# Graph network, four layers on one core: layer-1 rows kept in edge order, with a node-to-last-edge map made by one-hot matmuls

### What does this kernel compute?

```python
def gat_layer(x, W, attn_l, attn_r, bias, src, dst, num_nodes):
    H, D = attn_l.shape
    feat = (x @ W).reshape(num_nodes, H, D)
    el = jnp.sum(feat * attn_l[None], axis=-1)
    er = jnp.sum(feat * attn_r[None], axis=-1)
    e = jax.nn.leaky_relu(el[src] + er[dst], NEG_SLOPE)
    ...                                  # softmax over the edges of one dst: alpha
    msg = feat[src] * alpha[:, :, None]
    rst = jax.ops.segment_sum(msg, dst, num_segments=num_nodes)
    return rst + bias.reshape(1, H, D)
h = gat_layer(x, W1, al1, ar1, b1, src, dst, N_NODES)   # 4 heads x 16
h = jax.nn.elu(h.reshape(N_NODES, -1))
h = gat_layer(h, W2, al2, ar2, b2, src, dst, N_NODES)   # 1 head x 128
...
x = _layernorm(x + layer1(x)); x = _layernorm(x + layer2(x)); ...
```

### Which lines change?

The scatter of stage b and the table `hidden_t` go. Stage b stores its rows in edge order (`hidden_e`, one plain DMA per tile), followed by 128 copies of the constant row. Stage c gathers from `hidden_e` by a new index, HID: the place of the last edge into the node `src`, or one of the constant rows if there is none.

That index is made in stage a, in steps put ahead of each tile's own (`extra`). A histogram over `dst`, split into 256 low and 196 high values, is summed in PSUM by one-hot matmuls of bfloat16 (steps 0 to 16, three edge tiles each). In step 18 its prefix sum gives the last edge of every node. From step 19 on, two edge tiles each, every `src` is looked up by a one-hot matmul against the table and a masked sum on VectorE. TensorE's statistics products now use one PSUM bank in place of two, and the fill of `hidden_t` is gone. In stage b the two clamps of the ELU move from VectorE to ScalarE (`Relu`). `Chain` counts on one semaphore for the whole program.

```diff
-        def pipeline(eng, stages, between=()):
+        def pipeline(eng, stages, between=(), extra=None):
...
+                if extra is not None:
+                    extra(g)
                 for lag, stage in stages:
...
         def stat_products(i, j):
...
-            count(nc.tensor, "n_dots", i, j, 2)
+            count(nc.tensor, "n_dots", i, j, 1)
             for k in range(DP):
-                ins = nc.tensor.matmul(bank[4 + s][:, 4 * k:4 * k + 4], dxT[:, k * P:(k + 1) * P], bT[:],
+                ins = nc.tensor.matmul(bank[4][:, 4 * k:4 * k + 4], dxT[:, k * P:(k + 1) * P], bT[:],
...
+        MAP_TABLE = -(-NG // 3) + 1
+        MAP_LOOK = MAP_TABLE + 1
+        def map_steps(build, middle, look):
+            def extra(g):
+                if g < MAP_TABLE:
+                    for n in range(3 * g, min(3 * g + 3, NG)):
+                        if n >= 0:
+                            build(n)
+                elif g == MAP_TABLE:
+                    middle()
+                else:
+                    for n in range(2 * (g - MAP_LOOK), min(2 * (g - MAP_LOOK) + 2, NG)):
+                        look(n)
+            return extra
...
+        def map_vector(v):
+            def build(n):
+                s = n % 3
+                ring_wait(v, "hist_mm", n - 2)
+                for c in range(GT):
+                    t = GT * n + c
+                    v.tensor_scalar(ohlo[s][:, c, :], iota[:], dlo[:, t:t + 1], None, ALU.is_equal)
+                    ins = v.tensor_scalar(ohhi[s][:, c, :], iota[:, 0:HI], dhi[:, t:t + 1], None, ALU.is_equal)
+                ins.then_inc(S("hist_oh"), 1)
...
+            def hot(n):
+                ring_wait(v, f"slb{n % 4}", n // 4 + 1, 16)
+                ring_wait(v, "look_mm", 2 * (n - 1))
+                for h in range(2):
+                    ins = v.tensor_scalar(oht[n % 2][:, h, :], slb[n % 4], pcol[:, h:h + 1], None, ALU.is_equal)
+                ins.then_inc(S("look_oh"), 1)
+            def pick(n):
+                for half in range(2):
+                    ring_wait(v, "look_mm", 2 * n + half + 1)
+                    for c in range(2):
+                        t = GT * n + 2 * half + c
+                        ins = v.scalar_tensor_tensor(picked[:, 2 * half + c, :], iota[:, 0:HI], shi[:, t:t + 1],
+                                                     bank[(1, 5)[half]][:, c * HI:(c + 1) * HI],
+                                                     ALU.is_equal, ALU.mult, accum_out=found[:, t:t + 1])
+                    ins.then_inc(S("look_pick"), 1)
+            def look(n):
+                if n == 0:
+                    hot(0)
+                if n + 1 < NG:
+                    hot(n + 1)
+                pick(n)
...
+        def map_tensor(pe):
+            def build(n):
+                s = n % 3
+                ring_wait(pe, "hist_oh", n + 1)
...
+                for c in range(GT):
+                    t = GT * n + c
+                    k = min(P, E - t * P)
+                    for h in range(2):
+                        ins = nc.tensor.matmul(bank[1][:, h * HI:(h + 1) * HI], ohlo[s][0:k, c, h * P:(h + 1) * P],
+                                               ohhi[s][0:k, c, :], start=False, stop=t == NT - 1 and h == 1)
+                ins.then_inc(S("hist_mm"), 1)
...
+            def look(n):
+                ring_wait(pe, "look_oh", n + 1)
+                for half in range(2):
+                    ring_wait(pe, "look_pick", 2 * n + half - 1)
+                    for c in range(2):
+                        at = (2 * half + c) * P
+                        o = bank[(1, 5)[half]][:, c * HI:(c + 1) * HI]
+                        for m in range(4):
+                            ins = nc.tensor.matmul(o, oht[n % 2][:, m // 2, at:at + P], table[:, m % 2, m // 2, :],
+                                                   start=m == 0, stop=m == 3)
+                    ins.then_inc(S("look_mm"), 1)
...
-            pipeline(pe, [(-1, stat_turn), (0, turn), (-1, stat_products), (0, project)])
+            pipeline(pe, [(-1, stat_turn), (0, turn), (-1, stat_products), (0, project)], extra=map_tensor(pe))
...
-            pipeline(v, [(0, statistics(v))])
+            pipeline(v, [(0, statistics(v))], extra=map_vector(v))
...
-            pipeline(v, [(-1, weighing(v, "b", feat, HF, HEADS)), (1, join), (0, scanning(v, "b", HF)), (0, split)],
+            pipeline(v, [(-1, weighing(v, "b", feat, HF, HEADS)), (1, join), (0, scanning(v, "b", HF))],
                      rates_vector(v))
...
         def b_scalar(a):
-            def expo(i, j):
+            def split(i, j):
                 s = j % 2
+                count(a, "b_scan", i, j)
+                nc.scalar.activation(hT[0:HF, s, 1, :], G[0:HF, s, :], ACT.Relu, bias=b1n[:], scale=-1.0) \
+                    .then_inc(S("b_min"), 1)
+                nc.scalar.activation(hT[0:HF, s, 0, :], G[0:HF, s, :], ACT.Relu, bias=b1c[:, 0:1])
                 count(a, "b_min", i, j)
-                nc.scalar.activation(hT[0:HF, s, 1, :], hT[0:HF, s, 1, :], ACT.Exp).then_inc(S("b_exp"), 1)
+                nc.scalar.activation(hT[0:HF, s, 1, :], hT[0:HF, s, 1, :], ACT.Exp, scale=-1.0) \
+                    .then_inc(S("b_exp"), 1)
...
-        def b_pool(pool):
+        def b_sync(sp):
             def step(i, j):
-                count(pool, "b_row", i, j)
-                scatter(pool, lambda c: outr[:, j, c, 0:HW], hidden_t, LAST, RING * i + j, S(f"b_sc{j}"))
+                count(sp, "b_row", i, j)
+                sp.dma_start(hidden_row(RING * i + j), outf[:, j, 0:GT * HW]).then_inc(S(f"b_out{j}"), 16)
...
         def c_pool(pool):
...
-                gather(pool, lambda c: ring[:, j, 0, c, 0:HW], hidden_t, SRC, RING * i + j, S(f"c_in{j}"))
+                gather(pool, lambda c: ring[:, j, 0, c, 0:HW], hidden_e, HID, RING * i + j, S(f"c_in{j}"))
```

More of the change, by code:

```diff
@@ L38 @@
 CH = 2 * P
+LO = 2 * P
+HI = -(-N // LO)
 NQ = NT * P // CH
@@ L63, in dram @@
         return nc.dram_tensor(name, shape, dt, kind="Internal").ap()
-    hidden_t = dram("hidden_t", (N, HW))
+    hidden_e = dram("hidden_e", (EP + P, HW))
+    srclo_d = dram("srclo_d", (EP,), BF16)
     x1_t = dram("x1_t", (N, F))
@@ L110, in program @@
         b1c = sb("b1c", [HF, 4])
+        b1n = sb("b1n", [HF, 1])
         m1c = sb("m1c", [P, 1])
@@ L115, in program @@
         hcol = sb("hcol", [HF, P])
-        hconst = sb("hconst", [P, DK, HW])
+        hrow = sb("hrow", [P, HW])
+        tri = sb("tri", [P, P])
+        iota = sb("iota", [P, LO], BF16)
+        pcol = sb("pcol", [P, 2])
+        hpad = sb("hpad", [P, 1])
+        dlo = sb("dlo", [P, NT])
+        dhi = sb("dhi", [P, NT])
+        shi = sb("shi", [P, NT])
+        srclo = sb("srclo", [P, CH], BF16)
+        table = sb("table", [P, 2, 2, HI], BF16)
+        found = sb("found", [P, NT])
         wmean = sb("wmean", [P, 4])
@@ L139, in program @@
         cont = sb("cont", [P, EP], U8)
-        idx = sb("idx", [P, 4, NT + 8], I32)
-        SRC, DST, LAST, FIRST = range(4)
+        idx = sb("idx", [P, 5, NT + 8], I32)
+        SRC, DST, LAST, FIRST, HID = range(5)
         lastR = sb("lastR", [P, NT])
@@ L208, in program @@
         R1 = G
+        flat = outf.rearrange("p r e -> p (r e)")
+        bits = flat.bitcast(BF16)
+        BW = GT * (LO + HI)
+        oh3 = blocks[2].bitcast(BF16)[:, 0:BW]
+        slots = [bits[:, 0:BW], bits[:, BW:2 * BW], oh3]
+        ohlo = [t[:, 0:GT * LO].rearrange("p (c n) -> p c n", n=LO) for t in slots]
+        ohhi = [t[:, GT * LO:BW].rearrange("p (c n) -> p c n", n=HI) for t in slots]
+        oht = [bits[:, n * 2 * GE:(n + 1) * 2 * GE].rearrange("p (h e) -> p h e", h=2) for n in range(2)]
+        slb = [bits[:, 4 * GE + n * GE:4 * GE + (n + 1) * GE] for n in range(4)]
+        mcols = [flat[:, n * 2 * HI:(n + 1) * 2 * HI] for n in range(5)]
+        picked = oh3[:, 0:4 * HI].rearrange("p (k n) -> p k n", n=HI)
         phase = sem("phase")
@@ L310, in program, with __init__ @@
         class Chain:
[L314 to L323, removed]
+            done = 0
+            def __init__(self, eng):
+                self.eng = eng
             def do(self, ins):
-                ins.then_inc(self.sem, 1)
-                self.n += 1
+                ins.then_inc(S("dve_chain"), 1)
+                Chain.done += 1
                 return ins
             def hold(self):
-                self.eng.wait_ge(self.sem, self.base + self.n)
+                self.eng.wait_ge(S("dve_chain"), Chain.done)
             def link(self, ins):
@@ L385, in prep_sync @@
             prep_sync.loads = len(loads)
+            sp.wait_ge(S("srclo"), 1)
+            sp.dma_start(srclo_d.rearrange("(q c) -> q c", c=CH), srclo[0:NQ, :]).then_inc(S("srclo_out"), 16)
             sp.wait_ge(S("cont_made"), 2)
@@ L392, in prep_sync @@
             sp.dma_start(cont[:], cont_d[0, :].partition_broadcast(P)).then_inc(S("cont_in"), 16)
+            sp.wait_ge(S("hrow"), 1)
```

(177 more changed lines are left out.)

25 lines of the change are left out of this document (5 added, 20 removed), and 5 rows, old and new, of the table SHARED.

### What did one profiled run look like?

One profiled execution on the slowest core, in us unless ns is written; L12 is line 12 of the kernel. 1 busy time (PEld: TensorE's weight loads), 2 busy tenths in 40 slices (PEclk: granted clock), 3 DMA queues, 4 the chain that ended last, 5 costly groups with the idle time before them and its releaser, 6 DMA issues. The chain is left out here.

```text
span 2773.3 us, 28541 instructions
## 1 busy us (share of the span) xinstructions
PE 1400.6 (51%) x5681; PEld 1041.2 (38%) x5681; DVE 1879.8 (68%) x7535; ACT 1050.4 (38%) x2862; POOL 1867.7 (67%) x1774
## 2 busy tenths in 40 slices
PE   3877777555550000026551445399999600009984
PEld 3877777544440000015441444344444300005552
DVE  6655555586673777778772899678888633447873
ACT  0222222112223766636552566456666500003332
POOL 4777777437776888837776777336666577745776
PEclk9555555555555555555555665599999855555655
DMA  4655555100004776637773777723333245544541
GB/s 168 185 151 155 157 159 161 52 3 16 20 21 144 253 249 241 238 124 252 238 236 131 225 251 257 230 81 114 113 106 104 68 142 155 157 127 135 157 137 52
DMA packets 240835, 413.67 MB, mean 149 GB/s; under 512 B 84469, under 2 KB 91475, under 8 KB 240532
## 3 DMA queue, kind: packets, MB, share of 16 engines
q1 hardware_dynamic: 177156, 309.47, 34.1%
q0 software_dynamic: 56448, 89.52, 11.0%
q10 hardware_dynamic: 7056, 12.85, 1.2%
HBM read 226.08 MB, written 199.13 MB: 153 GB/s over the span
## 5 line engine op out<-in xcount | busy, mean ns | idle before, releaser
L597 POOL DMA_INDIRECT x_t<-outr,idx x392 | 432.7, 1104 | 316.5 <-ACT outr L653 215.1
L591 POOL DMA_INDIRECT ring<-in_x_dram,idx x392 | 375.2, 957 | 149.2 <-issue 119.2
L591 POOL DMA_INDIRECT ring<-x_t,idx x392 | 381.9, 974 | 138.0 <-issue 117.2
L653 ACT ACTIVATE outr<-z,rn 128x128 f32<-128x128 f32 x784 | 322.6, 483 | 314.5 <-DMA out_dram<-outr,idx 100.2
L669 PE MATMUL bank<-ident,own 128*98 128x128 f32 x4 | 1.3, 439 | 653.6 <-SPq L271 377.7
L591 POOL DMA_INDIRECT ring<-hidden_t,idx x196 | 279.1, 1424 | 68.9 <-issue 59.4
L597 POOL DMA_INDIRECT hidden_t<-outr,idx x196 | 204.8, 1045 | 122.1 <-ACT outr L1161 66.6
L597 POOL DMA_INDIRECT out_dram<-outr,idx x196 | 192.7, 983 | 100.8 <-issue 58.5
L1089 DVE TENSOR_TENSOR_SCAN G<-cont,G,bank 64x512 f32<-64x512 uint8 (+1 forms) x192 | 240.6, 1253 | 11.1 <-PE bank L1383 9.2
L669 PEld LDWEIGHTS bank<-ident,own 128*98 128x98 f32 x4 | 0.5, 178 | 654.0 <-SPq L271 377.8
L1135 PE MATMUL bank<-ident,msg 128*64 128x128 f32 (+1 forms) x588 | 153.4, 415 | 133.4 <-DVE msg L1074 131.3
(11 more groups left out here) (310 smaller groups left out, 4051.8 us busy)
## 6 DMA issues: line engine op xcount, KB each, us to landing
x_e<-outr SPq DMA_DIRECT2D x147, 256.0 KB
xload<-x_e SPq DMA_DIRECT2D x147, 256.0 KB
ring<-x_t SPq DMA_DIRECT2D x97, 256.0 KB
out_dram<-xT SPq DMA_DIRECT2D x97, 256.0 KB
hT<-in_x_dram SPq DMA_DIRECT2D x48, 512.0 KB
xd_e<-ring ACTq DMA_DIRECT2D x49, 256.0 KB
xload<-xd_e SPq DMA_DIRECT2D x49, 256.0 KB
ring<-x_e SPq DMA_DIRECT2D x49, 256.0 KB, 2.9
```

Of the source, the lines that this page charges most:

```text
L591: nc.gpsimd.indirect_dma_start(to(c), None, table, bass.IndirectOffsetOnAxis(ap=idx[:, kind, (g + 1) * GT + c:(g + 1) * GT + c + 1].bitcas ...
L597: nc.gpsimd.indirect_dma_start(table, bass.IndirectOffsetOnAxis(ap=idx[:, kind, (g + 1) * GT + c:(g + 1) * GT + c + 1].bitcast(U32), axis= ...
L653: ins = nc.scalar.activation(to[:, k, :], frm[:, k, :], ACT.Identity, bias=sc[:, k, 1:2], scale=sc[:, k, 0:1])
```

### How long did it take before?

| | |
|---|---|
| median of 3 runs | 2769.37 us (2766.14 to 2772.35) |
| profiled execution, its own time | 2775.08 us |
| span in the profile | 2773.3 us |
| busy: TensorE / VectorE / ScalarE / GpSimd | 1400.6 / 1879.8 / 1050.4 / 1867.7 us |
| mean granted TensorE clock | 0.601 of full |

### Faster or slower?

The edit cost 3.9% of the run time.

The changed kernel takes 2876.57 us (median of 8 runs, 2867.8 to 2886.24) beside 2768.64 us before (8 runs, 2766.14 to 2774.88): a ratio of 1.0388, 95% interval 1.0369 to 1.0407, that is 107.9 us slower. The span of the profiled execution is 2878.2 us.

What follows compares the result with a forecast made beforehand. Stage a was taken as bound by GpSimd's gather issue, stage b by scatters, stage c by gathers. Stage a's +160 and stage b's -15 summed to +145, cut to +120: 2890 us, range 2745 to 2945, chance of slower 0.70.

Steps and rivals of the forecast that it cites:

- Stage a, forecast +160: Stage a: the added map takes it to about 655 us in place of 495, 160 us more.
- the loop through both engines: Stage a look-up steps: TensorE's products wait for VectorE's statistics, behind picks and look-ups; some 15.5 us, over 25 steps.
- A histogram step: Stage a: 24 matmuls cost 4 us on TensorE's 7.8, passing the gathers' 10.1; 17 steps at about 12 us.
- the rest of the stage: Stage a outside histogram and look-up steps: 20 us for the middle and 45 for the rest.
- The price per two-byte matmul: Stage a, TensorE: no row measured one; taken as 0.17 us, bounded above by 0.25 us for 128 four-byte columns.
- Stage b, forecast -15: Stage b: loses the scatters that bound it and gains about 15 us.
- The new stage: Stage b after: loop of scan, clamps, exponential, join, about 4.2 us per tile; four formerly hidden rate steps return some 30.
- The old stage: Stage b before: bound by scatters at 1.33 us each, 5.2 us per tile, about 255 us in all.
- the clamps: Stage b: two clamps and the exponential take 3 x 0.63 us in the new loop.
- The full sum: Whole kernel: stages a and b together, with stage c still bound by its gathers, give +145 us.
- the discount to +120: Whole kernel: forecast set at +120 us, below +145, as the two-byte matmul price was a guess on the high side.
- The strongest way to a faster kernel: Busier TensorE gets full clock, map hides under gathers, stage b gains up to 45; about 2730 us; chance of faster 0.24.

### Why was the prediction right: stage a's loop outweighed what stage b gave back?

**Main cause.** The slowdown lies in stage a, which grew by 155.0 us, and there in the look-up steps. They were put ahead of each tile's statistics on VectorE, and VectorE's copy of TensorE's products stood behind the statistics. TensorE's next products waited for that copy, since one PSUM bank held them. So each step ran products, projection, look-ups, picks and statistics one after the other, 15.9 us on the mean, where a tile had taken 10.1 us at the pace of GpSimd's gathers. Moving that one copy ahead of the statistics, with all work kept, brought the kernel from 2876.6 to 2735.2 us; two PSUM banks for the products in place of one brought it to 2731.7. Leaving out the map altogether, so that stage c gathers other rows, gave 2724.0. Neither half closes the loop alone: stage a ends at 547.0 us with the look-ups and two banks, at 538.1 with one bank and no look-ups, and at 692.2 with both. Of the map's cost in stage a, some 147 us (692.2 to 545.5) went with the loop, the higher clock that came once it was cut included, and 7 us are what the work itself still costs.

The Trainium skill states in "PSUM — Partial Sum Buffer", section "Engine vs sequencer instructions", that VectorE's queue is strictly first in, first out. This trace agrees: the products that one copy reads had ended at 431.9 us, and the copy ran at 445.86, behind the picks and the 5.0 us of statistics that stood ahead of it.

**Stage a, forecast +160, measured +155.0.** The forecast named the loop through both engines and put it at 15.5 us per look-up step: products and projection 4.8, look-ups 5.4, last pick 0.6, statistics 5. In the step shown these took 5.1, 4.9, 0.7 and 5.0, with 0.3 from the copy to the products; the mean step was 15.9. A histogram step was put at 12 us with TensorE as its limit and took 10.5 on the mean, with VectorE as the limit (149.49 of 150 us busy). So the mechanism was right, and the closeness of the sum is in part luck: by these means the 17 histogram steps were put some 26 us too long, the 25 look-up steps some 10 us and the rest of the stage some 6 us too short. The price per two-byte matmul, guessed as 0.17 us, was good: 2.77 us for 16 in the histogram step, 4.91 for 32 in the look-up step. For a single matmul on the lower clock the Trainium skill, "TensorE: Matmul & The Clock Gate", section "Back-to-back issue gap", gives columns divided by 1.2 GHz, by which 196 columns are estimated at 0.163 us; it adds that the weight load ahead of each matmul, which both of these rows have, also sets the spacing. The rows lie on either side of that estimate: 0.173 us each in the histogram step, at a granted clock of 0.50, and 0.153 in the look-up step, where the clock was 0.50 in the first 4 us and 0.86 in the last.

**Stage b, forecast -15, measured -50.9.** This is the term that was mis-sized, and on the side of before. The new stage was put at 49 x 4.2 + 30 = 236 us and took 231.1, by errors that offset each other: a tile took 3.87 us, and all that is not tiles about 41. The old stage was put at 255 us, the scatters alone at 1.33 us each (196 of them make 260, a slip of 5 us). It took 282.0: 9.0 us before the first scatter (580.2 to 589.2), 264.2 us of scatters (to 853.4), and 8.8 us until stage c could start. The first and the last scatter of the kernel before:

```profile
589.23 1.01 POOL L597 DMA_INDIRECT hidden_t<-outr,idx  x1 [62.67 <-ACT outr L1161]
...
852.46 0.97 POOL L597 DMA_INDIRECT hidden_t<-outr,idx  x1 [0.30 <-issue]
```

The difference of 255 and 236, 19 us, had been rounded down to 15. With the store in edge order but the clamps put back on VectorE, stage b took 209.6 us, 72.4 less than before; the move of the clamps to ScalarE gave 21.5 of that back.

The forecast had the clamps at 0.63 us each on ScalarE, by the row of the exponential; they took 0.72 and 0.71, with starts 0.63 and 0.61 apart. On VectorE the two start 0.40 us apart, and the tile is shorter by 0.32 us. The Trainium skill, "ScalarE: Activation LUTs", section "What ACT_TABLE_LOAD costs", gives about 280 ns + 0.833 ns per element for an activation whose bias is a column in memory, and 186 ns + 0.833 ns per element with constants, by which 512 elements are estimated at 707 and 613 ns; the trace agrees, with 707 and 722 ns for the clamps and 614 for the exponential.

**The total.** The full sum was +145; the discount to +120 was taken because the matmul price was thought high; the price was nearly right. What brought the time below the sum was stage b, so that +120 came close to the measured value is in part luck. In the two profiled executions the stages make 155.0 - 50.9 and +0.8 elsewhere, 104.9 us; the medians differ by 107.9.

**The full clock did not rescue it.** The strongest way to a faster kernel was said to be a full TensorE clock under more load, with a time of 2730 us. The clock did rise, from 0.50 to 0.70 in the look-up stretch, and the step stayed at 16 us, of which TensorE stood 4.7 us in the wait for the copy. With the copy moved the clock was 0.83 and the time 2735.2 us, close to that figure; the loop was what had to go.

### What carries over to other kernels?

When work is threaded into a loop that runs in order on two engines, follow what each engine waits for once around, not only the sum per engine: here no engine was full and the look-up step took 15.9 us in place of 10.2. A small copy that frees another engine belongs as early in its own engine's program as its data allow, ahead of work for which nobody waits. Before moving an operation to a less busy engine, see whether it lies in the loop that sets the pace: the two clamps here did, and on ScalarE they made each tile 0.32 us longer.

### What was not expected of the hardware?

- TensorE's granted clock rose where its recorded busy share fell: 0.50 at 116.15 of 150 us before, 0.70 at 104.11 of 150 after. The 0.70 is a mean of stretches at the two levels, 1.2 and 2.4 GHz. The step shows it: the clock was 0.50 in the first 4 us of the unbroken run of 32 look-up matmuls (4.91 us) and 1.00 right behind it (440.2 to 441.5 us), where eight transposes take 1.04 us, which took 1.97 us in the kernel before; behind the 4.8 us wait it was 0.50 again (430.0 to 432.0), and the eight products take 1.84 us, and 1.03 us at 1.00 in the kernel with the copy moved. The transposes before:

```profile
306.06 1.97 PE L1004 MATMUL bank<-ident,ring 128*128 128x128 f32 x8 [2.31 <-DMA ring<-in_x_dram,idx]
```

- The histogram's comparisons on VectorE are dear by their number: 24 of them fill the 4.5 us from 154.83 until the statistics start at 159.35, 0.19 us from start to start for 196 or 256 two-byte columns.
- Stage c kept its time though its gathers now read one of the 128 constant rows for every node without incoming edges: 348.7 us beside 350.9 before, and 345.4 us with rows spread by `src` divided by two.
